# Latent attention with keys and queries projected already turned, scores in row groups, unrolled units of a pair of heads

### What is the reference?

```python
h = rmsnorm(x, g1)                        # (4, 512, 256)
q = (h @ Wq).reshape(B, S, 16, 16)        # 16 heads of 16
c = h @ Wdkv                              # latent, 128 wide
k = (c @ Wuk).reshape(B, S, 16, 16)
v = (c @ Wuv).reshape(B, S, 16, 16)
scores = einsum('bqhd,bkhd->bhqk', q, k) / sqrt(16)
scores = where(causal, scores, -1e9)
a = softmax(scores, axis=-1)
out = einsum('bhqk,bkhd->bqhd', a, v).reshape(B, S, 256)
x = x + out @ Wo
```

### What does the change do?

Queries and keys are projected with the weights as the stationary operand, so that they come out turned, with no stack and no transpose. The key weights are laid out with zeros (u_hi, u_lo: 512 columns for the keys), so that a bank holds four heads in row groups of 32 partitions, 16 rows of which are zero. ScalarE writes the high part of each bank, VectorE the low part. The scores of two heads, in two row groups, are three fp32r products each. The work is cut in units (LU): two heads by query tile 3, by tiles 2 and 0, or by tile 1; 24 units per batch and 96 in all, written out with no loop. p_s holds two units of two banks, p_f is a ring of three banks for everything else, and `prep` and `late` say at which unit of a batch the next batch's projections and this batch's outputs are put. One maximum instruction serves both heads.

```diff
-LP = LH // 2
 LG = LH // 4
 MASKED = -1e30
-KEPT = TB * (TB + 1) // 2 * P
-FIRST = [i * (i + 1) // 2 * P for i in range(TB)]
-NB_P = 4
-LAG = 2
-NB_S = 5
+LU = [[(3, 0)], [(2, 0), (0, 3 * P)], [(1, 0)]]
+LN = len(LU)
...
-        kT = sc.sb("kT", [P, LP, S], F32R)
-        qT = sc.sb("qT", [P, LH, S], F32R)
-        nmx = sc.sb("nmx", [P, LH, TB])
+        qh = sc.sb("qh", [P, 2, KD, S], F32R)
+        ql = sc.sb("ql", [P, 2, KD, S], F32R)
+        kh = sc.sb("kh", [P, 2, LG, S], F32R)
+        kl = sc.sb("kl", [P, 2, LG, S], F32R)
...
-        turned_stacks = [("ST", a) for a in range(2 * LP)]
...
+        PU = 2 * LN
+        UB = LG * PU
+        NU = B * UB
+        TAIL = 18
+
+        prep = {1: [("T", k) for k in range(KD)], 4: [("C", 0)], 18: [("V", 0)], 21: [("V", 1)]}
+        for n in range(KD):
+            prep[6 + 2 * n] = [("Q", n)]
+        for n in range(LG):
+            prep[10 + 2 * n] = [("K", n)]
+        first = [f for w in sorted(prep) for f in prep[w]]
+        late = {PU * g + 13: (0, [("N", g)]) for g in range(LG - 2)} | {PU * g + 13 - UB: (-1, [("N", g)]) for g in (LG - 2, LG - 1)}
+        late |= {20: (0, [("O", 0)]), 9: (-1, [("O", 1)]), 11: (-1, [("Y", 0)]), 12: (-1, [("Y", 1)])}
+
+        def pieces(g):
+
+            return [("P", g, 0), ("P", g, 1)] if g % LN < 2 else [("P", g, 0)]
+
+        def fills_at(g):
+
+            b, w = divmod(g, UB)
+            out = [(0, f) for f in pieces(g - 1)] if 0 <= g - 1 < NU else []
+            if w in late and 0 <= b + late[w][0] < B:
+                out += [(b + late[w][0], f) for f in late[w][1]]
+            if b + 1 < B:
+                out += [(b + 1, f) for f in prep.get(w, [])]
+            return out
+
+        order = [(0, f) for f in first] + [x for g in range(NU + TAIL) for x in fills_at(g)]
+        SPLIT = ("T", "C", "Q", "K")
+        split_no = {x: n for n, x in enumerate(x for x in order if x[1][0] in SPLIT)}
+
+        def scalar_takes(x):
+            f = x[1]
+            if f[0] == "P":
+                return (f[1] % LN, f[2]) in ((0, 0), (1, 0))
+            return f[0] in ("V", "O")
+
+        ring = Ring(order, scalar_takes, 3)
...
-            def turn_stack(c, f, b):
-                if f[1] % LP == 0:
-                    pe.wait_ge(m["stacked"], UP + 2 * b + f[1] // LP + 1)
-                bank = fill(c, f)
-                src = kst if f[1] < LP else qst
-                for i in range(TB):
-                    last = nc.tensor.transpose(bank[:, i * P:(i + 1) * P], src[:, i, f[1] % LP, :], ident[:, :])
-                last.then_inc(m["tp_full"], 1)
...
+                elif f[0] in ("C", "Q"):
+                    out_of((b, ("T", KD - 1)))
+                    c0 = D if f[0] == "C" else f[1] * P
+                    steps = [(w, x, k) for w, x in ((w_hi, xh), (w_hi, xl), (w_lo, xh)) for k in range(KD)]
+                    for j, (w, x, k) in enumerate(steps):
+                        last = nc.tensor.matmul(out, w[:, k, c0:c0 + P], x[:, k, :], start=(j == 0), stop=(j == len(steps) - 1))
+                elif f[0] == "K":
+                    out_of((b, ("C", 0)))
+                    for j, (u, c) in enumerate(((u_hi, ch_), (u_hi, cl_), (u_lo, ch_))):
+                        last = nc.tensor.matmul(out, u[:, f[1] * P:(f[1] + 1) * P], c[:, :], start=(j == 0), stop=(j == 2))
+                elif f[0] == "V":
+                    out_of((b, ("C", 0)))
+                    for t in range(2):
+                        i = 2 * f[1] + t
+                        for j, (c, u) in enumerate(((ch_, u_hi), (ch_, u_lo), (cl_, u_hi))):
...
+            def scores(g):
+                b, group, pair, n = unit(g)
+                if g % UB == 0:
+                    out_of((b, ("K", LG - 1)))
+                pe.wait_ge(m["exp_ready"], UP + 2 * g - 2)
+                for j, (q, k) in enumerate(((qh, kh), (qh, kl), (ql, kh))):
+                    for i, c0 in LU[n]:
                         nk = (i + 1) * P
+                        for hh in range(2):
+                            a = 2 * pair + hh
+                            rows = slice(32 * a, 32 * a + 32)
+                            nc.tensor.matmul(p_s[:, g % 2, hh, c0:c0 + nk], q[rows, b % 2, group // 2, i * P:(i + 1) * P],
+                                             k[rows, b % 2, group, 0:nk], start=(j == 0 and (i, c0) == LU[n][0]), stop=False)
+                for i, c0 in LU[n]:
+                    c1 = c0 + i * P
+                    for hh in range(2):
+                        last = nc.tensor.matmul(p_s[:, g % 2, hh, c1:c1 + P], ident_b[:, :], mask_b[:, :], start=False, stop=((i, c0) == LU[n][-1]))
...
-                        nc.tensor.matmul(p_s[:, bank, c0:c0 + nk], qT[:, h, i * P:(i + 1) * P], kT[:, h // 2, 0:nk], start=True, stop=False)
-                        last = nc.tensor.matmul(p_s[:, bank, c0 + nk - P:c0 + nk], ident_b[:, :], mask_b[:, :], start=False, stop=True)
...
+            for f in first:
+                if f == ("C", 0):
+                    pe.wait_ge(m["w_split"], UP + 1)
+                if f == ("K", 0):
+                    pe.wait_ge(m["pool_steps"], UP + POOL_STEPS)
+                fill(0, f)
+            pe.wait_ge(m["loaded"], LOADS)
+            scores(0)
+            for g in range(NU + TAIL):
+                if g + 1 < NU:
+                    scores(g + 1)
+                gg, j = divmod(g - 8, PU)
+                if 0 <= gg < B * LG and j < TB:
+                    values(gg, j)
+                for x in fills_at(g):
+                    fill(*x)
...
+                        if b > 0:
+                            act.wait_ge(m["full"], UP + ring.no[b - 1, ("Q", KD - 1)] + 1)
+                        ins = nc.scalar.activation(xh[:, f[1], :], src, ACT.Copy, scale=g_in[:, f[1]:f[1] + 1])
+                    elif f[0] == "C":
+                        if b > 0:
+                            act.wait_ge(m["full"], UP + ring.no[b - 1, ("V", 1)] + 1)
+                        ins = nc.scalar.activation(ch_[:, :], src, ACT.Copy)
                     else:
+                        act.wait_ge(m["s_full"], UP + (b - 1) * UB)
+                        if f[0] == "Q":
+                            ins = nc.scalar.activation(qh[:, b % 2, f[1], :], src, ACT.Copy, scale=LD ** -0.5)
+                        else:
+                            ins = nc.scalar.activation(kh[:, b % 2, f[1], :], src, ACT.Copy)
+                    ins.then_inc(m["high"], 1)
...
+            def exponential(g):
+                b, group, pair, n = unit(g)
+                act.wait_ge(m["max_ready"], UP + g + 1)
+                if g >= 4:
+                    act.wait_ge(m["full"], UP + ring.no[0, pieces(g - 4)[-1]] + 1)
+                for hh in range(2):
+                    for t, (i, c0) in enumerate(LU[n]):
+                        nk = (i + 1) * P
+                        last = nc.scalar.activation(prob[:, g % 4, hh, c0:c0 + nk], p_s[:, g % 2, hh, c0:c0 + nk], ACT.Exp, bias=nmx[:, g % 4, t, hh:hh + 1])
+                    last.then_inc(m["exp_ready"], 1)
...
+                    dve.wait_ge(m["high"], UP + split_no[b, f] + 1)
+                    if f[0] == "T":
+                        ins = nc.vector.scalar_tensor_tensor(xl[:, f[1], :], src, g_in[:, f[1]:f[1] + 1], as32(xh[:, f[1], :]), ALU.mult, ALU.subtract)
+                    elif f[0] == "C":
+                        ins = nc.vector.tensor_tensor(cl_[:, :], src, as32(ch_[:, :]), ALU.subtract)
+                    elif f[0] == "Q":
+                        ins = nc.vector.scalar_tensor_tensor(ql[:, b % 2, f[1], :], src, LD ** -0.5, as32(qh[:, b % 2, f[1], :]), ALU.mult, ALU.subtract)
                     else:
+                        ins = nc.vector.tensor_tensor(kl[:, b % 2, f[1], :], src, as32(kh[:, b % 2, f[1], :]), ALU.subtract)
+                    ins.then_inc(m["free_dve"], 1)
...
-            def stack(b, which):
-                dve.wait_ge(m["proj_out"], UP + (b + 1) * NPJ)
-                dve.wait_ge(m["av_done"], UP + b * LG - 1)
-                for src, dst, first_high, second_high, lows in ((k, kst, 0, 1, (2, 3)), (q, qst, 0, 2, (1, 3)))[which]:
-                    parts = dst.rearrange("p i a (e r d) -> p (i a e) r d", e=2, r=4)
-                    whole = src[:, :, :].rearrange("p i (h d) -> p (i h) d", d=LD)
-                    ch.step(nc.vector.tensor_copy(parts[:, :, first_high, :].bitcast(F32R), whole))
-                    nc.vector.tensor_copy(parts[:, :, second_high, :], parts[:, :, first_high, :])
-                    for r in lows:
-                        last = nc.vector.tensor_tensor(parts[:, :, r, :], whole, parts[:, :, first_high, :], ALU.subtract)
-                    last.then_inc(m["stacked"], 1)
...
+            def maxima(g):
+                n = g % LN
+                dve.wait_ge(m["s_full"], UP + g + 1)
+                for t, (i, c0) in enumerate(LU[n]):
```

(180 more changed lines are left out.)

397 lines of the change are left out of this document (57 added, 340 removed).

### What did one profiled run look like?

The page is one execution under the profiler, slowest core; times in us unless marked ns, Lnnn a source line. Parts: engine busy times, 40 slices in busy tenths (PEclk is TensorE's granted clock), DMA queues, the critical chain, the costliest instruction groups (busy, mean ns, idle before and its releaser), DMA issues. The chain is left out here.

```text
span 1972.1 us, 25541 instructions
## 1 busy us (share of the span) xinstructions
PE 1588.0 (81%) x8522; PEld 951.8 (48%) x8522; DVE 1177.4 (60%) x2236; ACT 858.1 (44%) x1497; POOL 267.9 (14%) x230
## 2 busy tenths in 40 slices
PE   3688847999999999999999985587777867319991
PEld 2455425555455444554465433364545555306771
DVE  5544475778757877578756875766655564601114
ACT  1455514455535454355535531264645554203332
POOL 3100001211122112121112110100000000152220
PEclk9998868999999999999999987698988999559996
DMA  3100001000100010000000001500000000621214
GB/s 112 40 1 1 1 8 49 6 12 12 33 6 12 12 33 12 6 12 12 12 6 12 12 7 61 116 1 1 0 0 0 0 1 1 219 97 60 65 60 138
DMA packets 63243, 61.56 MB, mean 31 GB/s; under 512 B 20544, under 2 KB 54336, under 8 KB 62880
## 3 DMA queue, kind: packets, MB, share of 16 engines
q1 hardware_dynamic: 59728, 50.83, 8.9%
q0 software_dynamic: 3408, 9.34, 1.3%
HBM read 41.21 MB, written 18.81 MB: 30 GB/s over the span
## 5 line engine op out<-in xcount | busy, mean ns | idle before, releaser
L1073 DVE TENSOR_SCALAR xa_ex<-xa_ex 128x1024 f32<-128x1024 f32 x256 | 183.4, 716 | 181.0 <-ACT xa_ex L960 179.5
L960 ACT ACTIVATE xa_ex<-xa_p_s 128x1024 f32<-128x1024 f32 x256 | 261.1, 1023 | 45.1 <-PE xa_p_s L818 44.8
L818 PE MATMUL xa_p_s<-xa_qT,xa_kT 64*128 64x512 f32 x1024 | 255.9, 617 | 10.2 <-ACT xa_kT L915 5.7
L829 PE MATMUL xa_p_o<-xa_ex,xa_kv 128*64 128x512 f32 x1024 | 252.8, 612 | 13.8 <-DVE xa_ex L1073 13.8
L1082 DVE TENSOR_TENSOR xa_acc<-xa_acc,xa_ex 128x1024 f32<-128x1024 f32 x192 | 256.1, 1334 | 6.6
L908 ACT ACTIVATE xa_kv<-xa_p_bg 128x512 f32<-128x512 f32 x128 | 77.1, 602 | 230.7 <-PE xa_p_bg L768 230.6
L1546 ACT ACTIVATE la_prob<-la_p_s,la_nmx 128x512 f32<-128x512 f32 (+3 forms) x256 | 126.2, 532 | 108.3 <-DVE la_nmx L1682 106.3
L757 POOL TENSOR_TENSOR xa_kv<-xa_t 128x256 f32<-128x256 f32 x64 | 67.2, 1050 | 725.6 <-DVE xa_t L989 725.6
L1682 DVE TENSOR_REDUCE la_nmx<-la_p_s 128x1 f32<-128x512 f32 (+3 forms) x256 | 114.6, 485 | 77.3 <-PE la_p_s L1404 76.7
L829 PEld LDWEIGHTS xa_p_o<-xa_ex,xa_kv 128*64 128x64 f32 x1024 | 61.7, 137 | 188.1 <-issue 149.0
L818 PEld LDWEIGHTS xa_p_s<-xa_qT,xa_kT 64*128 64x128 f32 x1024 | 87.0, 185 | 116.9 <-issue 58.8
(11 more groups left out here) (305 smaller groups left out, 2734.9 us busy)
## 6 DMA issues: line engine op xcount, KB each, us to landing
xa_rcp<-xa_inverse_rows SPq DMA_DIRECT2D x62, 128.0 KB, 2.8
rows<-la_blank SPq DMA_DIRECT2D x39, 129.0 KB, 6.3
me_xt<-rows SPq DMA_DIRECT2D x39, 129.0 KB, 2.1
xw_cx<-in_ctx SPq DMA_DIRECT2D x4, 1024.0 KB, 5.4
me_w1s<-in_L_ffn_w SPq DMA_DIRECT2D x8, 512.0 KB, 10.7
me_w2s<-in_L_ffn_w SPq DMA_DIRECT2D x8, 512.0 KB, 10.5
me_w1s<-routed SPq DMA_DIRECT2D x8, 512.0 KB, 8.0
xw_cx<-in_L_xattn_Wkv SPq DMA_DIRECT2D x4, 512.0 KB, 5.4
```

Source lines behind the costliest of these rows:

```text
L818: last = nc.tensor.matmul(p_s[:, u % 2, j, :], kT[rows, p % 2, c * P:(c + 1) * P], qT[rows, p % 2, :], start=True, stop=True)
L829: last = nc.tensor.matmul(p_o[j * XD:(j + 1) * XD, :], kv[:, p % 2, c, P + j * XD:P + (j + 1) * XD], ex[:, u % 4, j, :], start=(c == 0), s ...
L960: nc.scalar.activation(ex[:, u % 4, :, :], p_s[:, u % 2, :, :], ACT.Exp, scale=XD ** -0.5).then_inc(m["exp_ready"], 1)
L1073: nc.vector.tensor_scalar(e, e, LO, HI, ALU.max, ALU.min).then_inc(m["clipped"], 1)
```

### What were the times without the change?

| | us |
|---|---|
| median of 3 runs | 1979.8 |
| lowest, highest | 1969.56, 1985.31 |
| profiled execution | 1973.89 |
| its span in the profile | 1972.1 |
| PE / PE weight load busy | 1588.0 / 951.8 |
| VectorE (DVE) / ScalarE (ACT) busy | 1177.4 / 858.1 |
| GpSimd (POOL) busy | 267.9 |

### What was expected?

It took TensorE to bound scoring, with serial work between batches: 96 units at about 3.1 us (298 us), start 35 and tail 16 make the stage 349 us, 104 less, so 1875 us; range 1825 to 1930 us at 8 in 10.

### Faster or slower?

Run time went down by 6.7%.

The kernel after takes 1848.1 us (median of 4 runs, 1846.19 to 1850.12) against 1982.53 us (median of 4, 1969.56 to 1985.31): ratio 0.9334, 95% interval 0.929 to 0.9378. It is faster by some 134 us, where 105 were forecast, and inside the range. The profiled execution of before is a quicker one than its median, so the two profiled executions differ by 126.9 us only.

What follows compares the result with a forecast made beforehand.

Steps and rivals of the forecast that it cites:

- While heads are scored, TensorE bounds: Scoring part of a round in the kernel before: TensorE busy 18.48 of 20 us at full clock.
- The other 46 us of a round are serial: Kernel before, beside sixteen head steps of 61 us: next batch's stacks, turns and copies, then sums, outputs and residual.
- sixteen steps of 3.81 us: Scoring in a round of the kernel before: one head step costs 3.81 us, sixteen are 61 us.
- The row groups run side by side, at 0.2 us per unit for one more product: Scores of the new kernel: 1,280 more columns per pair of heads, 0.6 us, so 0.2 us per unit.
- The losing case: Heads one after another, units waiting for buffers: 4.3 us a unit, stage 464, kernel 1990 us; slower by over 1% 0.06.
- The price of 0.25 us per 512 columns: Cost put on the added score columns of the new kernel, about 0.25 us per 512 columns.
- 3.1 us per unit: Steady pace of the new stage: base plus added terms, about 3.1 us for each of 96 units, 298 us.
- 2.54 us per unit: Base of a new unit: a third of the work of two heads, 3.81 x 2 / 3.
- 0.25 us for the outputs: Turned sums, outputs and residual product now inside the units: some 6 us per batch, 0.25 us per unit.
- 0.1 us for two score buffers: Added to each new unit for having two score buffers instead of five banks.
- Start 35 us: Start of the new stage, with no stacks to build and turn: 35 us, against about 53 us before.
- Tail 16 us: End of the new stage, after its units: 16 us.

### Why was the prediction right, and the step that missed?

The main cause of the measured gain: before, keys and queries of each next batch were stacked by VectorE, turned by TensorE and copied out between two batches, with no scores beside them; this work is gone. With the stacks of the later batches left out of the kernel before, a round of a batch took 85.7 us instead of 107.25 and the kernel 1912.63 us instead of 1977.17. So 21.6 us per round, 64.7 of the 128.2 us that the stage won, are the stacks, their turns and copies. In the start of the stage, by the trace, those of the first batch took another 22.6 us. The stretch between two batches shrank from 32.8 to 12.1 us by it.

The change brought a round to 73.75 us. The remaining 11.9 us per round are, net of the added products, what is left when the rest of that stretch also lies beside scores and TensorE's waits between heads are filled. This part is argued from the traces and was not run alone, but for one piece: with all preparation of the next batch at one place the new kernel took 10.3 us more, 3.4 us per boundary, with a spread of 16 us over its executions.

The lower clock between batches (0.66 from 1360 to 1380 us in the trace of before) is part of the 21.6 us. An estimate from that trace: after a wait of 4.57 us 32 transposes took 8.77 us, and at the pace ahead of the wait, 1.09 us for eight, they would have taken 4.4, so the clock is worth at most some 4 us per round. It was not run alone.

Point by point:

- "While heads are scored, TensorE bounds": right for the new kernel, where it is busy 148.07 of 150 us at full clock, and with two of three score products left out the kernel took 1812.41 us, 35.7 less. For the kernel before it was too strong: it was read from one stretch, busy 18.48 of 20 us, while over 74.4 us of scoring TensorE was busy 61.13 us.
- "The other 46 us of a round are serial": wrong in size. That is the round of 107.25 us less sixteen steps of 3.81 us; the trace has 32.8 us from the last head's values to the next scores, and the rest lies in slower steps between.
- Unrolling as such was given no term, rightly: the old kernel with its loop written out took 1981.6 against 1980.07 us, ratio 1.001 (0.9991 to 1.0029).
- The row groups run side by side, at 0.2 us per unit for one more product: right. Two products cost 0.38 us per unit. With both heads in one row group the kernel took 1909.03 us, 60.9 more; that is the way in which the forecast could have come out far worse, and even then the kernel stayed faster than before. The losing case put a unit at 4.3 us, with waits for score buffers besides; with one row group it took 3.60 us and such waits hardly showed. The price of 0.25 us per 512 columns was said to be read from products of the old kernel that start 0.31 us apart; in the new one it is 0.23 us. The Trainium skill says in "TensorE: Matmul & The Clock Gate", section "The mechanism", that matmuls on slices at different multiples of 32 partitions run concurrently; the trace agrees, with 0.23 us for two products of 512 columns against 0.46 in one group.
- 3.1 us per unit: right as a sum, with 73.75 / 24 = 3.07 in a full round; its parts are borne out only in part. One head step of 3.81 us, in which TensorE never waited, had been taken for all, so 2.54 us per unit; over a whole round, less the 32.8 us boundary, the old kernel spent 74.45 us, 3.10 per unit, as some steps waited for copies. In the new kernel these waits are gone, so the step without waits was the fitting base; but the prediction gave no reason for them to go, and had they stayed, a unit would have taken some 0.5 us more. That part was luck. The two smaller terms, 0.25 us for the outputs and 0.1 us for two score buffers, were not run alone; in the trace of after TensorE's products wait 2.8 us in the whole stage for exponentials to free a buffer. From the first to the last scores it was 287.7 us against 298, since the last batch prepares no other.
- Start 35 us: this is the step that missed. From the first statistics to the first scores the new kernel takes 20.95 us; before it was 55.85. The forecast took away about 18 us for stacks and turns, but 34.9 us went. Two things had been put at nothing. First, ahead of the first projection, GpSimd's 6.92 us memset of the wide query tile holds up a cast on VectorE, which takes 7.22 us where it takes 0.69 alone; the new kernel has no such tile. Second, the statistics of the later batches, behind which TensorE waited 2.42 us for the latent, now come after the first scores. The stacks themselves, from their first cast to the first scores, took 22.6 us. These three make some 31.5 of the 34.9 us; it is a reading of the trace, and none of them was run alone. With the memset moved to the head of the stage in the old kernel, an operation on 128x4 took 4.62 us instead and the first scores came only 0.4 us sooner (55.4 us), so at that place moving it wins nothing. And the 34.9 us are not all gain: what the stage spends outside the start and three full rounds grew from 75.2 to 82.4 us, with a wait of TensorE of 6.21 us in the first batch.
- Tail 16 us: right, 1532.2 to 1548.2.

The sum is 324.6 us for the stage instead of 349: 14 us from the start and 10 from the units. Some 2.5 us remain to the forecast of 1875 us. It took the stage's saving from the median of before, 1979.8 us, while the stage was read in an execution of 1973.89 us, 5.9 us shorter; the stages around this one give back 1.4 us, the median of after lies 1.1 us over its profiled execution, and 1875.8 was rounded down.

### What carries over to other kernels?

Ask of every stretch between two batches what work stands there with nothing beside it, and first whether a different layout of a projection makes that work needless; here that was worth 21.6 us per round, against 11.9 us for all that better placing and the rest brought. Where a product is split into high and low parts and the contraction is short, give each head its own group of 32 partitions and run two heads at once: here two more products per head cost 36 us in all, and with both heads in one group the kernel took 60.9 us more, nearly all that leaving out the stacks had won in the rounds (64.7 us). Price a steady pace by the whole round, not by one good step. Of what stands ahead of the first scores, ask whether they need it.

### What did the runs show of the hardware that was not expected?

- Products in different row groups overlapped over more than their neighbour in the program. With three products of one head written ahead of three of the other, a unit of 512 columns still took 0.90 us to its masks; with two tiles, six products per head, 1.35 us instead of 1.01, and a product of the second head started 0.01 us after the first head's second one. The Trainium skill's "TensorE: Matmul & The Clock Gate", section "The mechanism", says that matmuls start in program order, with no reordering. The starts in this trace differ from that if the instructions stood in the order of the program, and there the measurement decides; the trace has the starts alone, so the order in which they were loaded is not shown.
- A GpSimd memset of 6.92 us stopped VectorE only at some operations. Statistics, and an operation on two tensors of 4 columns at 0.16 us, went on beside it, while a cast of 1,024 columns (7.22 us instead of 0.69) and an integer operation on 4 columns (4.62 us) waited for its end. The Trainium skill says in "SBUF — State Buffer", section "SBUF: two separate sides", that VectorE in a two-port mode and GpSimd take one port pair as an exclusive lock for a whole instruction, and the other blocks fully; both traces agree with a block to the memset's end. Which mode an operation ran in they do not show.
